# Four-layer transformer on one core: VectorE's order in layer 0's attention, and layer 3's scores a slice later

**Trace summary.** The page is one execution under the profiler, slowest core; times in us unless marked ns, Lnnn a source line. Parts: engine busy times, 40 slices in busy tenths (PEclk is TensorE's granted clock), DMA queues, the critical chain, the costliest instruction groups (busy, mean ns, idle before and its releaser), DMA issues. The chain is left out here.

```text
span 1989.6 us, 42847 instructions
## 1 busy us (share of the span) xinstructions
PE 1606.1 (81%) x12569; PEld 1127.2 (57%) x12585; DVE 1146.9 (58%) x3797; ACT 898.1 (45%) x2117; POOL 579.6 (29%) x830
## 2 busy tenths in 40 slices
PE   0788888876999959998994898888845858888887
PEld 0555555552344437777993665555533645666665
DVE  3677677653566434434443777777741127777774
ACT  0456666652444424334552555554421214555554
POOL 0011111111344336541222234444441012333331
PEclk9999999996999969998997888888877878999999
DMA  6422222218950000001224433332202233444552
GB/s 219 96 66 65 64 64 64 64 33 260 290 147 1 0 0 30 26 31 55 62 62 111 99 81 87 87 93 77 69 6 79 86 76 76 98 102 82 109 90 49
DMA packets 213917, 162.04 MB, mean 81 GB/s; under 512 B 21981, under 2 KB 196927, under 8 KB 213414
## 3 DMA queue, kind: packets, MB, share of 16 engines
q1 hardware_dynamic: 197360, 134.01, 26.3%
q0 software_dynamic: 10496, 19.31, 4.1%
q10 hardware_dynamic: 5942, 7.24, 1.1%
HBM read 69.11 MB, written 92.80 MB: 81 GB/s over the span
## 5 line engine op out<-in xcount | busy, mean ns | idle before, releaser
L472 ACT ACTIVATE prob<-T 128x384 f32<-128x384 f32 (+1 forms) x768 | 364.5, 525 | 130.2 <-PE T L291 94.1
L250 PE MATMUL S<-tri,ident_b 128*128 128x256 bf16 x512 | 151.4, 296 | 95.5 <-DMA stack<-parts_dram 51.8
L574 DVE TENSOR_REDUCE rowmax<-S 128x1 f32<-128x128 f32 x512 | 144.7, 283 | 129.5 <-PE S L269 126.6
L575 DVE TENSOR_REDUCE rowmax<-S 128x1 f32<-128x256 f32 x512 | 211.4, 413 | 0.0
L577 DVE TENSOR_REDUCE rowmax<-S 128x2 f32<-128x512 f32 x256 | 164.5, 684 | 52.3 <-PE S L273 52.3
L313 PE MATMUL O<-prob,vaug 128*32 128x256 f32 (+1 forms) x3072 | 192.3, 371 | 1.4 <-ACT prob L472 1.4
L694 POOL TENSOR_TENSOR X<-X,gated 128x256 f32<-128x256 f32 (+1 forms) x48 | 35.1, 731 | 430.5 <-DVE gated L635 429.3
L250 PE MATMUL T<-tri,ident_b 128*128 128x256 bf16 x512 | 149.0, 291 | 2.5 <-DMA stack<-shift 2.0
L269 PE MATMUL S<-stack 65*128 65x256 bf16 x512 | 149.6, 292 | 0.0
L289 PE MATMUL T<-stack 128*128 128x256 bf16 x512 | 148.3, 290 | 0.0
L460 ACT ACTIVATE oTn<-O 128x256 f32<-128x256 f32 x192 | 73.4, 382 | 153.6 <-PE O L313 153.5
(11 more groups left out here) (404 smaller groups left out, 3976.8 us busy)
## 6 DMA issues: line engine op xcount, KB each, us to landing
stack<-parts_dram SPq DMA_DIRECT2D x192, 192.0 KB, 4.2
parts_dram<-parts SPq DMA_DIRECT2D x96, 192.0 KB, 2.3
sparse_x<-zeros SPq DMA_DIRECT2D x1, 16896.0 KB, 61.8
sparse_y<-zeros SPq DMA_DIRECT2D x1, 16896.0 KB, 121.2
parts_dram<-parts SPq DMA_DIRECT2D x96, 128.0 KB, 1.9
parts_dram<-parts SPq DMA_DIRECT2D x96, 64.0 KB, 1.6
prob<-sparse_x SPq DMA_DIRECT2D x72, 64.0 KB, 1.8
sparse_y<-prob POOLq DMA_DIRECT2D x72, 64.0 KB, 1.8
```

Of the source, the lines that this page charges most:

```text
L250: pe.matmul(bank[:, 0:384].rearrange("p (a c) -> p a c", a=3)[:, 0:3:2, :], m.ident_b[:, :], m.tri2[:, tri, :, :], start=True, stop=False, ...
L472: act.activation(m.prob[:, h % PRING, 0:W], m.T[h % 2][:, 0:W], ACT.Exp, scale=scale)\
L574: dve.tensor_reduce(m.rowmax[:, 0, h:h + 1], S[:, 0:128], AX.X, ALU.max)
L575: r = dve.tensor_reduce(m.rowmax[:, 1, h:h + 1], S[:, 128:384], AX.X, ALU.max)
```

**Starting point.**

- median of 3: 1999.52 us (1988.28 to 2000.23)
- profiled execution: 1991.5 us, span 1989.6 us, mean TensorE clock 0.91
- busy over the span: PE 81%, DVE 58%, ACT 45%, POOL 29%
- 75 to 480 us (layer 0, and the start of what follows): PE, DVE, ACT busy: 337.48, 272.00, 233.76 us of 405
- 1580 to 1960 us (layer 3): PE, DVE, ACT busy: 312.08, 257.02, 176.97 us of 380
- one turn of layer 0 (shift row of half 0 issued at 258.38, then 281.97): 23.59 us
- one turn of layer 3 (shift row of half 0 issued at 1757.61, then 1777.86): 20.25 us
- layer 0, PE T waits for DMA stack<-shift: 9 weight loads, 4.2 us in all, longest 1.7 us
- layer 3, PE S waits for DMA stack<-parts_dram: 16 times, 40.5 us in all, longest 10.9 us

**Computes.**

```python
xn = _layernorm(x, axis=-1)
# layer 0: 16 heads of 8, scale 1/sqrt(128)
q = _split_heads(x @ Wq.T + bq); k = _split_heads(x @ Wk.T + bk); v = _split_heads(x @ Wv.T + bv)
scores = jnp.einsum('hbnd,hbmd->hbnm', k, q) * SCALE
out = jnp.einsum('hbnm,hbmd->hbnd', jax.nn.softmax(scores, axis=-1), v)
s = moved(out) @ Wo.T + bo
h = jax.nn.silu(gate) * up                  # SwiGLU, hidden 384
...
# layer 3: 16 heads of 8, scale 1/sqrt(8), causal
Q = _apply_rope(proj(W_q), positions, sin, cos); K = _apply_rope(proj(W_k), positions, sin, cos)
scores = jnp.where(causal, einsum('bhnd,bhmd->bhnm', Q, K) / sqrt(D_K), -inf)
head = jnp.einsum('bhnm,bhmd->bhnd', jax.nn.softmax(scores, axis=-1), V)
```

**Change tried.**

`part_slices` gives the slices of the remainder, the middle and the low part. Layer 2: (4, 4, 4) as before. Layer 3: (5, 5, 5) as before. Layer 0: (5, 6, 6) where all three were 5, and the remainder stands behind the maxima of slice 5, no longer ahead of them. In layer 0 the feed-forward's VectorE operations follow the division of the output. In layer 3 `lag` is 2 where it was 1: scores and maxima come a slice later, and with them `shift_slice` goes from (5, 1) to (6, 2). The order in which SyncE issues is the same as before.

```diff
--- before.py
+++ after.py
@@ -141,10 +141,11 @@
         split_dve = Steps(sem("split_dve"), "rest low")
         parts_out = Steps(sem("parts_out"), "high middle low", 16 * 2)
         turn_new = 2 if causal else 3
-        lag = 1 if causal else 2
+        split = turn_new + (2 if rope else 1)
+        lag = 1 if causal and not rope else 2
+        part_slices = (split + 1, split + 1, split + 1) if causal else (split + 1, split + 2, split + 2)
         shift_slice = (4 + lag, lag)
         shifts_after = 1 if rope else 3
-        split = turn_new + (2 if rope else 1)
         stacks_in = [Steps(sem(f"stacks_in{i}"), ["half"], 16 * 2) for i in range(2)]
         v_act = Steps(sem("v_act"), "v")
         score_pe = Steps(sem("score_pe"), [f"h{h}" for h in range(HEADS)])
@@ -483,7 +484,7 @@
                             act.wait_ge(shift_in[half].sem, shift_in[half].at(b - 1, "half"))
                         act.activation(m.shift[half][:, :], shift_bank[0:16, 0:N], ACT.Copy, scale=-1.0)\
                            .then_inc(shift_act.sem, 1)
-                    if s == split + 1 and new is not None:
+                    if s == part_slices[1] and new is not None:
                         act.wait_ge(split_dve.sem, split_dve.at(new, "rest"))
                         if exists(new - 1):
                             act.wait_ge(parts_out.sem, parts_out.at(new - 1, "middle"))
@@ -547,13 +548,18 @@
                 p = t.parity
                 q = (p + 1) % 2
                 prev, cur, nxt, new = (t.batch(a) for a in (-1, 0, 1, 2))
+
+                def remainder():
+
+                    dve.wait_ge(split_act.sem, split_act.at(new, "high"))
+                    if exists(new - 1):
+                        dve.wait_ge(split_dve.sem, split_dve.at(new - 1, "low"))
+                    dve.tensor_tensor(m.rest[:, :, :], m.rc[:, :].rearrange("p (o n) -> p o n", o=2),
+                                      m.parts[:, 0, :, :], ALU.subtract).then_inc(split_dve.sem, 1)
+
                 for s in range(SLICES):
-                    if s == split + 1 and new is not None:
-                        dve.wait_ge(split_act.sem, split_act.at(new, "high"))
-                        if exists(new - 1):
-                            dve.wait_ge(split_dve.sem, split_dve.at(new - 1, "low"))
-                        dve.tensor_tensor(m.rest[:, :, :], m.rc[:, :].rearrange("p (o n) -> p o n", o=2),
-                                          m.parts[:, 0, :, :], ALU.subtract).then_inc(split_dve.sem, 1)
+                    if s == part_slices[0] and causal and new is not None:
+                        remainder()
                     if s == 0 and new is not None:
 
                         if exists(new - 1):
@@ -595,13 +601,15 @@
                         for k in range(TT):
                             dve.tensor_scalar(m.xn[:, k, :], xtile(m.X, new, k, 1), m.mean_var[:, k, 0:1],
                                               m.rstd[:, k:k + 1], ALU.subtract, ALU.mult).then_inc(ln_dve.sem, 1)
-                    if s == split + 1 and new is not None:
+                    if s == part_slices[0] and not causal and new is not None:
+                        remainder()
+                    if s == part_slices[2] and new is not None:
                         dve.wait_ge(split_act.sem, split_act.at(new, "middle"))
                         if exists(new - 1):
                             dve.wait_ge(parts_out.sem, parts_out.at(new - 1, "low"))
                         dve.tensor_tensor(m.parts[:, 2, :, :], m.rest[:, :, :], m.parts[:, 1, :, :], ALU.subtract)\
                            .then_inc(split_dve.sem, 1)
-                    if nxt is not None:
+                    if nxt is not None and causal:
                         F.vector(dve, nxt, q, s)
                     if s in (1, 2) and prev is not None:
 
@@ -619,6 +627,8 @@
                         dve.tensor_tensor(m.o[:, k, :].rearrange("p (h d) -> p h d", d=HD), heads[:, :, 0:HD],
                                           m.rsum[:, k, :].unsqueeze(2).broadcast_to([P, HEADS, HD]), ALU.mult)\
                            .then_inc(norm_dve.sem, 1)
+                    if nxt is not None and not causal:
+                        F.vector(dve, nxt, q, s)
                     if s == turn_new + 1 and new is not None and rope:
                         for i in range(2):
                             dve.wait_ge(proj_pe.sem, proj_pe.at(new, proj_pe.names[i]))
```

**Predicted.** In layers 0 and 3 a turn was taken as a loop over three engines and SyncE's queue, including transfer landings. Sum: 1999.5 + 26 (layer 0, fifteen turns) + 5 (layer 3) = 2030 us, range 1996 to 2050 us.

**Outcome.** Change in run time: +2.7%.

| | before | changed |
|---|---|---|
| median | 1999.88 us (4 runs, 1988.28 to 2003.86) | 2057.05 us (4 runs, 2035.63 to 2059.44) |
| ratio, 95% interval | | 1.0272 (1.0204 to 1.0341) |
| profiled span, mean TensorE clock | 1989.6 us, 0.91 | 2057.5 us, 0.89 |
| layer 0: mean of 12 inner turns | 23.98 us | 27.31 us |
| layer 0: 1st to 29th shift row issued | 331.8 us | 378.9 us |

A turn is the time between two issues of the shift row of the same half; each turn issues two rows, and the 12 inner turns run from the 4th row issued to the 28th. Between the first and the 29th row issued, layer 0 grew by 47.1 us and layer 3 by 9.0 us.

A forecast was written before the change was run, and what follows sets the result against it.

The forecast's parts named there:

- The direction and its mechanism: Layer 0: slower, as SyncE issues half 0's shift row behind a later low part, 2.7 us later; slower by over 1%: 0.68.
- the growth of the turn in layer 0: Layer 0: row 2.7 us later, less 0.8 us, lengthens a 23.6 us turn by 1.5 to 2 us; about +26 us.
- both gains: Layer 0: earlier division and VectorE's earlier maxima in slice 5 together free some 1.3 us a turn.
- The gain from the earlier division: Layer 0: division ahead of the feed-forward's two VectorE operations ends some 0.8 us sooner, shortening the shift matmul's 2.10 us wait.
- The gain from the remainder behind the maxima of slice 5: Layer 0, slice 5: VectorE no longer stands 2.20 us before the remainder; its maxima start about 0.6 us sooner.
- Layer 3: Layer 3: stack lands as much later as it is wanted later; about +0.3 us a turn, +5 us.
- The other side: Row's landing has slack in layer 0, layer 3's stack wait vanishes: about 1960 us; faster by over 1%: 0.12.

**Why the prediction was wrong.**

**The main cause.** The change makes the low part of layer 0 behind the maxima of slice 6. SyncE issues in order and has half 0's shift row behind the low part. In the turn shown the row is ready at 258.20 us and is issued at 261.31, 3.1 us later; before the change that was 0.7 us. TensorE needs the row in slice 0 of the next turn, stands for about 2.6 us in each of 14 turns (36.3 us in all; before 2.0 us), and then works at a granted clock of 0.52 to 0.55 for 6.7 us. Layer 0's turn grows from 23.98 to 27.31 us. With the row issued ahead of middle and low, and nothing else changed, the kernel took 1977.2 us instead of 2057.05. The Trainium skill, "DMA: Bandwidth & Descriptors", section "Anatomy of one DMA — SWDGE (gpsimd) path", says that a semaphore is waited for on the issuing sequencer before dispatch, and not by the DMA engines. By that rule, the trace agrees for SyncE: it waits for the low part, and the row that the program issues behind it stands ready for 3.1 us.

**The direction and its mechanism** (slower, because the shift row stands behind a low part that is made later) were right. The row was forecast 2.7 us later. Counted from the start of slice 6's maxima it went after 0.18 us before the change (258.20 to 258.38) and after 2.86 us in the changed kernel (258.45 to 261.31), which is 2.7 us later. That 261.31 also stands near the time that was forecast, about 261.1, is chance, since it is the turn of another batch. The kernel was forecast at 2030 us with a range up to 2050, and 2057.05 lies above it.

**The step that failed: the growth of the turn in layer 0**, put at 1.5 to 2 us a turn, +26 us. It was 3.3 us a turn, and 47 us over the 28 issues of the trace. The sum priced the late row and took all that follows the wait at the speed of the rows before; the clock was not priced at all. Four kernels take the growth apart, the first three by turns at full clock:

| turn of layer 0 | us |
|---|---|
| before the change | 23.3 to 23.6 |
| both gains, row issued ahead of middle and low | 21.8 |
| row behind low, the wait filled with 22 throw-away matmuls | 24.4 |
| the changed kernel, the wait open, low clock behind it | 27.3 |

From the third to the fourth kernel the row still lands 2.51 us after its issue, and the clock falls where it had been held: 2.9 us a turn that the sum had at nothing. From the second to the third the row's place costs 2.5 us, near the forecast 2.7; it is what is left after the second kernel's new waits for the stack (0.9 to 1.4 us a turn). From the first to the second, the gains (with the row's earlier place) come to 1.6 us, where the prediction named 1.3 and the sum took off 0.8. So without the clock the turn would have grown by 0.9 us and not by 1.5 to 2, and these errors went against the one in the clock. The signs were there: one turn in three of the kernel before already had a granted clock of 0.93, with 0.66 around a wait of 2.1 us.

**The gain from the earlier division** (0.8 us a turn) was right in size where TensorE holds its clock, 0.8 to 0.9 us. Alone it took the kernel to 1975.25 us (ratio 0.9880), since the low clock of every third turn went with the longer wait: 1.3 us a turn in all. In the whole change the mean turn doesn't show it: 27.31 us with it, and 27.10 us with the slices of the parts alone. Turns with the same low clock of 0.88 do: 27.3 us with it, 28.0 to 28.2 without. With the earlier division all 12 inner turns have a clock of 0.87 or 0.88; without it three of 12 have 0.88 and nine have 0.94, so that it gave 0.8 us and lost about as much to the clock. Why the clock falls more often with it isn't isolated.

**The gain from the remainder behind the maxima of slice 5** (about 0.6 us a turn) isn't isolated either. With the row ahead of middle and low, where division and later parts act together, full-clock turns took 21.8 us against 22.5 to 22.7 us with the division alone: 0.8 us for moving all three parts and the row, in one trace each, and with 0.9 to 1.4 us a turn of new waiting for the stack in it. Nothing here says that 0.6 us was too much.

**Layer 3** (+5 us, since the stack lands as much later as it is wanted later) was right in its mechanism. The waits for the stack stayed (43.3 us after, 40.5 before), and with the row issued behind the parts all but the first went. The size is open: the later scores of layer 3 alone measured a ratio of 1.0024 (0.9998 to 1.0049), about +5 us with zero inside the interval. That the same later scores with the other order of issue would gain (1986.75 us, ratio 0.9951, 0.9918 to 0.9983) wasn't foreseen; the new wait for the row was taken for as costly as the one for the stack.

**The other side** (the row's landing has slack and the stack's wait in layer 3 vanishes, about 1960 us) didn't come about: TensorE waited 36.3 us for rows in layer 0 and 43.3 us for the stack in layer 3.

**What to carry to other kernels.**

Before an operation is moved in a software pipeline, list what its consumer's DMA queue issues behind it: a transfer that is ready but stands behind a late one lands late, and the order of issue is often the cheaper thing to change (80 us here for one line). Then price a new wait of TensorE twice, once as the wait and once for the matmuls behind it at the low clock, above all where the kernel already shows granted clocks under 1 behind waits of that size. A wait that is shortened can gain more than its length where the clock was lost behind it: 0.8 us less waiting gained 1.3 us a turn here. And compare turns at the same granted clock, since a mean over turns at different clocks hid a gain of 0.8 us here.

**What was not expected of the hardware.**

- A wait of 2.6 us cost 2.9 us more afterwards: granted clock 0.52 to 0.55 over 6.7 us in every inner turn, 1.00 with the wait filled by matmuls.
- Waits of the same size don't always cost the clock. In the kernel before, the 2.1 us wait for the division recurred in every turn, and only one turn in three had a clock below 1.00. With the slices of the parts alone, a wait of 2.68 us was followed by 0.54 for 6.7 us in one turn and by 1.00 in another, which had 0.72 around a wait of 2.11 us; from 100 to 400 us its clock was 0.92, and the changed kernel's 0.88.
- Waits of 1.2 to 1.3 us for the division were followed by no low clock: 1.00 over all of 100 to 400 us in the kernel with the division alone. With the row ahead of middle and low, one of 1.77 us for the stack had a clock of 0.72 around it, from 256 to 262 us.
